# Attention and feed-forward block on one core: two slots between scores and transposes, and one projection for keys and values

**Trace summary.** The page is one execution under the profiler, slowest core; times in us unless marked ns, Lnnn a source line. Parts: engine busy times, 40 slices in busy tenths (PEclk is TensorE's granted clock), DMA queues, the critical chain, the costliest instruction groups (busy, mean ns, idle before and its releaser), DMA issues.

```text
span 431.9 us, 11215 instructions
## 1 busy us (share of the span) xinstructions
PE 392.9 (91%) x3500; PEld 351.0 (81%) x3500; DVE 305.2 (71%) x1052; ACT 287.2 (66%) x873; POOL 333.4 (77%) x401
## 2 busy tenths in 40 slices
PE   5686987979999999999899999999999999798995
PEld 5675876959789987989799987998798979677985
DVE  2578996666876788577876788487866786556554
ACT  3385797667784878477875878478856795467122
POOL 4269737688996899769987899779976999578243
PEclk9578998989999999999999999999999999969999
DMA  6482331000000100010100110010000010000000
GB/s 209 172 307 99 105 117 29 25 2 2 27 3 11 41 27 0 0 49 0 27 0 12 36 27 0 0 49 27 0 0 24 0 27 2 26 0 26 2 25 26
DMA packets 13036, 16.86 MB, mean 39 GB/s; under 512 B 2384, under 2 KB 11344, under 8 KB 12880
## 3 DMA queue, kind: packets, MB, share of 16 engines
q1 hardware_dynamic: 12432, 15.78, 11.2%
q10 hardware_dynamic: 576, 0.73, 0.5%
HBM read 14.41 MB, written 2.10 MB: 38 GB/s over the span
## 4 chain that ended last, share of the span: by engine, by line
PE 58%; POOL 16%; DVE 12%; issue 9%; ACT 2%; DMA 2%; DVEq 0%; POOLq 0%; SPq 0%; ACTq 0%
PE G_ps L1120 12%; PE G_ps L1122 10%; PE G_ps L1121 10%; PE O_ps L1251 8%; PE S_ps L1217 8%; PE T_ps L1232 7%; POOL score L528 5%; POOL score L489 4%; POOL y_l L519 3%; DVE score L943 2%; DMA scratch<-in_wq 2%; DVE pT L967 2%; POOL x_rs L493 1%; DVE o_l L973 1%; DVE x_st L916 1%
## 5 line engine op out<-in xcount | busy, mean ns | idle before, releaser
L657 ACT ACTIVATE score<-score,neg_max 128x129 f32<-128x129 f32 (+1 forms) x256 | 113.4, 446 | 18.1 <-DVE neg_max L943 17.1
L489 POOL TENSOR_TENSOR score<-maskrow,bias 128x386 f32<-128x386 f32 x128 | 120.6, 963 | 3.6 <-PE T_ps L1232 1.9
L528 POOL TENSOR_SCALAR score<-score,rdenom 128x128 f32<-128x128 f32 x112 | 91.6, 828 | 22.1 <-DVE rdenom L951 21.6
L943 DVE CUSTOM_DVE_ANT_0 score<-S_ps,score 128x129 f32<-128x129 f32 (+1 forms) x256 | 76.3, 353 | 39.8 <-PE S_ps L1217 21.0
L666 ACT ACTIVATE score<-score,rdenom 128x128 f32<-128x128 f32 (+1 forms) x128 | 51.1, 448 | 35.1 <-DVE rdenom L951 35.1
L1232 PE MATMUL T_ps<-ident,score 128*128 128x128 f32 x384 | 55.3, 282 | 17.6 <-POOL score L528 13.2
L1232 PEld LDWEIGHTS T_ps<-ident,score 128*128 128x128 f32 x384 | 43.8, 144 | 22.5 <-issue 21.4
L1251 PE MATMUL O_ps<-pT,v_live 128*64 128x256 f32 (+1 forms) x512 | 52.0, 348 | 0.0
L657 ACT ACTIVATION_READ_ACCUMULATOR score<-score,neg_max 128x1 f32 x256 | 48.2, 188 | 0.0
L1217 PE MATMUL S_ps<-k_h,q_h 64*128 64x130 f32 (+1 forms) x256 | 43.4, 335 | 5.2 <-DVE neg_max L943 3.0
L1251 PEld LDWEIGHTS O_ps<-pT,v_live 128*64 128x64 f32 x512 | 33.5, 144 | 16.2 <-issue 6.5
(11 more groups left out here) (113 smaller groups left out, 1147.0 us busy)
## 6 DMA issues: line engine op xcount, KB each, us to landing
xs<-in_x SPq DMA_DIRECT2D x8, 256.0 KB, 3.0
scratch<-in_q SPq DMA_DIRECT2D x4, 512.0 KB, 3.5
scratch<-in_s SPq DMA_DIRECT2D x4, 512.0 KB, 4.8
scratch<-in_x SPq DMA_DIRECT2D x8, 256.0 KB, 2.7
out_rows<-out_sb SPq DMA_DIRECT2D x16, 128.0 KB, 1.7
bias<-in_bias_rows SPq DMA_DIRECT2D x1, 1544.0 KB, 7.5
scratch<-in_wo SPq DMA_DIRECT2D x2, 512.0 KB, 3.6
bias<-in_bias_rows SPq DMA_DIRECT2D x1, 772.0 KB, 10.6
```

Of the source, the lines that this page charges most:

```text
L489: g.tensor_tensor(score[:, h % RING, :], maskrow[:, :], bias[:, h, :], ALU.subtract).then_inc(score_bias, 1)
L528: i = g.tensor_scalar(score[:, s, c:c + w], score[:, s, c:c + w], rdenom[:, s, qt:qt + 1], None, ALU.mult)
L657: a.activation(score[:, s, c:c + w], score[:, s, c:c + w], ACT.Exp, bias=neg_max[:, s, qt:qt + 1], scale=-1.0, accum_out=denom[:, s, qt:qt ...
L943: v.tensor_tensor_reduce(out=score[:, s, c:c + w], in0=S_ps[i][:, s0:s0 + w], in1=score[:, s, c:c + w], scale=1.0, scalar=3.0e38, op0=ALU. ...
```

**Timings so far.**

- time, median of 3 runs: 431.85 us (431.21 to 433.22)
- the profiled execution: 433.66 us, its span 431.9 us
- mean granted TensorE clock: 0.964
- TensorE (PE) busy: 392.9 us, 91% of the span
- GpSimd (POOL) busy: 333.4 us, 77%
- VectorE (DVE) busy: 305.2 us, 71%
- ScalarE (ACT) busy: 287.2 us, 66%
- chain of waits, by engine: PE 58%, POOL 16%, DVE 12%, issue 9%, ACT 2%, DMA 2%

**Reference program.**

```python
xn = layernorm(x, g_in)
q = (xn @ Wq).reshape(b, n, H, DH).transpose(0, 2, 1, 3) * scale
kv = xn @ Wkv
k, v = (kv[..., :DH], kv[..., DH:])          # 64 wide each, one for all heads
k = jnp.concatenate([nk, k], axis=1)
v = jnp.concatenate([nv, v], axis=1)
sim = jnp.einsum('bhid,bjd->bhij', q, k) + bias
...                                           # causal mask, mask of valid keys
attn = jax.nn.softmax(sim, axis=-1)
out = jnp.einsum('bhij,bjd->bhid', attn, v)
out = layernorm(out.transpose(0, 2, 1, 3).reshape(b, n, INNER) @ Wo, g_out)
...
y = jax.nn.silu(layernorm(out) @ w1 + fc1_bias)
return x + out + 0.5 * (y @ w2 + fc2_bias)
```

**Patch.** The transposes of a pair stand two slots behind its scores, and the scaling of its exponentials and the reciprocals one slot behind. The values products move to even slots, the output projection and what follows it one slot later. The timetable of jobs is laid out anew for this. Keys and values come from one product with the 128 columns of `wkv` as weights, in slot 6: its 128 x 256 result (keys on partitions 0 to 63, values on 64 to 127) goes with a bias (minus the null value on the value half) to the buffer `kvT`. In slot 7 ScalarE and VectorE split the key half of `kvT` into high and low parts, once for each half of the partitions. The values come to `v_live` by two more TensorE transposes of `kvT`, set beside those of pair 1. The buffer `v_next`, the extra copy of the key columns in `wkv` and the separate last pairs go. Row 2 is taken out of the loop.

```diff
 STEADY = [
-    (0, "A", "F1", 2, 2, 0), (0, "B", "Q", 3, 0, 1), (1, "A", "F1", 3, 2, 2), (1, "B", "X", 0, -1, 0),
-    (2, "A", "W", 0, 1, 1), (3, "A", "Q", 0, -1, 2), (3, "A", "W", 1, 1, 0), (3, "B", "F2", 0, 2, 1),
-    (4, "B", "Q", 1, -1, 2), (5, "A", "F2", 1, 2, 0), (5, "A", "HT", 0, 1, 1), (6, "A", "F1", 0, 1, 2),
-    (6, "B", "Q", 2, -1, 0), (7, "A", "KV", 0, -1, 1), (7, "A", "F1", 1, 1, 2)]
+    (0, "A", "F1", 1, 2, 1), (0, "B", "Q", 3, 0, 2), (1, "A", "F1", 2, 2, 0), (1, "B", "F1", 3, 2, 1),
+    (1, "B", "X", 0, -1, 2), (2, "B", "Q", 0, -1, 0), (3, "A", "W", 0, 1, 1), (3, "B", "Q", 1, -1, 2),
+    (4, "A", "W", 1, 1, 0), (5, "A", "F2", 0, 2, 1), (5, "B", "Q", 2, -1, 2), (6, "A", "KV", 0, -1, 0),
+    (6, "B", "HT", 0, 1, 1), (7, "A", "F2", 1, 2, 2), (7, "B", "F1", 0, 1, 0)]
 SPECIAL = {
 
     -1: [(0, "A", "X", 0, -1, 0), (0, "A", "KV", 0, -1, 1), (0, "A", "Q", 0, -1, 2)],
...
         (3, "B", "Q", 0, -1, 2), (4, "A", "BT", 0, 0, 0), (4, "B", "Q", 1, -1, 2),
         (5, "B", "Q", 2, -1, 0), (6, "B", "KV", 0, -1, 1)],
 
-    B - 1: [(0, "A", "F1", 2, 2, 0), (0, "B", "Q", 3, 0, 1), (1, "A", "F1", 3, 2, 2), (2, "A", "W", 0, 1, 1),
-            (2, "B", "W", 1, 1, 0), (3, "A", "F2", 0, 2, 2), (3, "B", "F2", 1, 2, 1), (5, "A", "HT", 0, 1, 0),
-            (6, "A", "F1", 0, 1, 2), (6, "A", "F1", 1, 1, 1), (7, "A", "F1", 2, 1, 0), (7, "B", "F1", 3, 1, 2)],
-
-
-    B: [(2, "A", "W", 0, 1, 1), (3, "A", "W", 1, 1, 2), (3, "B", "F2", 0, 2, 0), (4, "B", "F2", 1, 2, 1),
-        (5, "A", "HT", 0, 1, 0), (PAIRS, "A", "F1", 0, 1, 2), (PAIRS, "A", "F1", 1, 1, 1),
-        (PAIRS, "A", "F1", 2, 1, 0), (PAIRS, "A", "F1", 3, 1, 2), (PAIRS, "A", "F2", 0, 1, 1),
-        (PAIRS, "A", "F2", 1, 1, 0)],
+    B - 1: [(0, "A", "F1", 1, 2, 1), (0, "B", "Q", 3, 0, 2), (1, "A", "F1", 2, 2, 0), (1, "B", "F1", 3, 2, 1),
+            (3, "A", "W", 0, 1, 2), (3, "B", "W", 1, 1, 0), (4, "A", "F2", 0, 2, 1), (5, "A", "F2", 1, 2, 2),
+            (6, "A", "HT", 0, 1, 1), (6, "B", "F1", 0, 1, 0), (7, "A", "F1", 1, 1, 2), (7, "B", "F1", 2, 1, 1)],
+
+
+    B: [(0, "A", "F1", 3, 2, 0), (3, "A", "W", 0, 1, 1), (3, "A", "F2", 0, 2, 2), (3, "B", "W", 1, 1, 0),
+        (6, "A", "F2", 1, 2, 2), (7, "A", "HT", 0, 1, 1), (PAIRS, "A", "F1", 0, 1, 0), (PAIRS, "A", "F1", 1, 1, 2),
+        (PAIRS, "A", "F1", 2, 1, 1), (PAIRS, "A", "F1", 3, 1, 0), (PAIRS, "A", "F2", 0, 1, 2),
+        (PAIRS, "A", "F2", 1, 1, 1)],
     B + 1: []}
...
-                    if not (isinstance(b, int) and b < 2):
-
-                        pool.wait_ge(out_ready, TT * (b - 1))
-                    else:
-                        pool.wait_ge(b2_half, 1)
+                if not (isinstance(b, int) and b < 2):
+
+                    pool.wait_ge(out_ready, TT * (b - 2) + t + 1)
...
+                    if pair_runs(b, p - 1) and not odd_on_vector(b, p - 1):
+                        normalise_odd(b, p - 1)
...
-                    for kind, j, c, _ in jobs_b(b, p - 1):
-                        if kind == "F1":
-                            y_low(j, c)
-                    if attends(b) and not (isinstance(b, int) and b == 0):
-                        normalise_odd(b, p)
-                    for kind, j, c, _ in jobs_a(b, p):
...
-                    if not first:
-
-                        act.wait_ge(scores_done, H * c)
-                    a.activation(k_h[:, 1:C1], G_ps[bank][:, 0:N], ACT.Copy).then_inc(k_hi, 1)
+                    if first:
+                        act.wait_ge(kv_zero, 1)
+                        act.wait_ge(kv_biased, 1)
+                    else:
+
+                        act.wait_ge(trans_done, PAIRS * (c - 1) + 2)
+
+                        act.wait_ge(k_ready, c)
+                    a.activation(kvT[:, :], G_ps[bank][:, 0:N], ACT.Identity,
+                                 bias=kv_bias[:, :]).then_inc(kvT_done, 1)
+
+            def high_keys(c):
+
+                act.wait_ge(kvT_done, c + 1)
+                if not (isinstance(c, int) and c == 0):
+
+                    act.wait_ge(scores_done, H * c)
+                for r in (0, DH):
+                    i = a.activation(k_h[r:r + DH, 1:C1], kvT[0:DH, :], ACT.Copy)
+                i.then_inc(k_hi, 1)
...
+                if p == 1:
+
+                    if not (isinstance(b, int) and b == 0):
+                        act.wait_ge(pv_done, COUPLES * b)
+                    a.activation(v_live[:, 0, :], T_ps[0][:, N + P + DH:N + 2 * P], ACT.Copy).then_inc(v_ready, 1)
...
-                if isinstance(b, int) and b == B:
-                    last_pairs()
-                for p in steps(b):
+                for p in range(PAIRS):
                     late, early = jobs_b(b, p - 1), jobs_a(b, p)
 
-                    if p % 2 == 0 and pair_runs(b, p - 3) and inside(b, 0, B - 1):
+                    if p % 2 == 1 and pair_runs(b, p - 4):
                         o_high(b, p // 2 - 2)
                     for kind, j, c, bank in late:
                         if kind in ("X", "Q", "KV", "HT"):
                             high(kind, j, c, bank)
                         if kind == "F1":
                             hidden(j, c)
+                    if pair_runs(b, p - 1):
+                        normalise_even(b, p - 1)
+                    if p == PAIRS - 1 and inside(b, 0, B - 2):
+                        high_keys(b + 1)
                     if attends(b):
                         exponentials(b, p)
                     for kind, j, c, _ in late:
...
                             high(kind, j, c, bank)
                         if kind == "F1":
                             hidden(j, c)
-                    if pair_runs(b, p - 1):
-                        even_transposed(b, p - 1)
-                    if attends(b):
-                        normalise_even(b, p)
+                    if pair_runs(b, p - 2):
+                        even_transposed(b, p - 2)
...
+            def low_keys(c):
+
+                dve.wait_ge(k_hi, c + 1)
+                for r in (0, DH):
+                    i = v.tensor_tensor(k_l[r:r + DH, 1:C1], kvT[0:DH, :], view(k_h[0:DH, 1:C1]), ALU.subtract)
+                i.then_inc(k_ready, 1)
...
-            def take_values(b):
-
-                if not (isinstance(b, int) and b == 0):
-                    dve.wait_ge(pv_done, COUPLES * b)
-                dve.wait_ge(kv_ready, b + 1)
-                v.tensor_copy(v_live[:, :, :], v_next[:, :, :]).then_inc(v_ready, 1)
...
                     late, early = jobs_b(b, p - 1), jobs_a(b, p)
                     if p == 1 and inside(b, 0, B - 2):
                         x_norm(b)
-                    if p == 2 and attends(b):
-                        take_values(b)
+                    if pair_runs(b, p - 1):
+                        denominators(b, p - 1)
                     if inside(b, 1, B):
-                        if p == 3:
+                        if p == 4:
                             attention_norm(0, b)
-                        if p == 4:
+                        if p == 5:
                             attention_norm(1, b)
-                        if p == 5:
+                        if p == 6:
                             h_norm(0, b)
                             h_norm(1, b)
                     if attends(b):
                         shift(b, p)
-
-                    if p % 2 == 0 and pair_runs(b, p - 3) and inside(b, 0, B - 1):
+                    if p == PAIRS - 1 and inside(b, 0, B - 2):
+                        low_keys(b + 1)
+                    if odd_on_vector(b, p - 1):
+                        normalise_odd(b, p - 1)
+
+                    if p % 2 == 1 and pair_runs(b, p - 4):
                         o_low(b, p // 2 - 2)
                     for job in late + early:
                         low(*job)
...
                     if p == 0 and inside(b, 0, B - 2):
                         x_statistics(b)
                     if inside(b, 1, B):
-                        if p == 3:
+                        if p == 4:
                             h_statistics(0, b)
-                        if p == 4:
+                        if p == 5:
                             h_statistics(1, b)
-                    if pair_runs(b, p - 1):
-                        odd_transposed(b, p - 1)
-                    if attends(b):
-                        denominators(b, p)
-                        if isinstance(b, int) and b == 0:
-                            normalise_odd(b, p)
+                    if pair_runs(b, p - 2):
+                        odd_transposed(b, p - 2)
...
-                        three(bank[:, 0:N], wk_h[:, kd, :], wk_l[:, kd, :], xT_h[:, kd, :], xT_l[:, kd, :],
-                              kd == 0, kd == KD - 1)
-                    for t in range(TT):
-                        rows = slice(t * P, (t + 1) * P)
-                        for kd in range(KD):
-                            last = three(bank[:, N + t * DH:N + (t + 1) * DH], xT_h[:, kd, rows],
```

(93 more changed lines are left out.)

7 lines of the change are left out of this document (1 added, 6 removed).

**After the run.** Change in run time: +11.6%.

The change makes the kernel slower: 482.13 us (480.15 to 484.78) beside 432.18 us (431.21 to 433.22), a ratio of 1.116 (95% interval 1.110 to 1.122). The profiled execution took 480.15 us, its span 478.3 us, 46.4 us more than the span before.

A forecast was written before the change was run, and what follows sets the result against it. The prediction took TensorE to set the pace: 431.85 - 7.5 (matmuls) - 9 (idle time at the transposes) + 2 (drain), about 417.5 us. It predicted 418 us, range 409 to 427.

The forecast's parts named there:

- the sign of the distance: Transposes two slots and scaling one slot behind the scores: said to cut TensorE's softmax waits, 9 of 15.5 us.
- TensorE bounds the steady rows, so what frees it is gained: Between 145 and 192 us: TensorE busy 45.44 of 47 us at full clock, GpSimd next with 41.14.
- Twelve small matmuls go, two transposes come, 1.0 us a row: KV job: 1.25 us of value matmuls go, two transposes of about 0.11 us come; net 8 us for eight rows.
- the split is in time in the steady rows: Keys split in two steps in slot 7, with some 4 us of matmuls behind it before the next row's scores.
- the 7.5 us of this term: KV job's matmul saving over eight rows, put at 7 to 8 us as the first row's may be lost.
- Two slots take the softmax waits off the transposes, 9 us: TensorE's waits at the transposes for the softmax of the pair just scored: 9 of 15.5 us should go.
- Nothing else moves on TensorE's path: Unstated, on TensorE: the sum has only terms for matmuls, idle time at the transposes and the drain.
- The granted clock stays: Unstated, on TensorE: full granted clock was cited between 145 and 192 us, and the sum has no clock term.
- The drain costs 2 us: End of the run: pipeline drains one slot later, behind the last scores, with little to fill TensorE; 2 us added.
- The strongest way to the other side: the score ring comes free a slot later, GpSimd falls behind, 440 us: Four-pair score ring: 56 slots each wait 0.4 us for the bias, adding 22 us; chance of slower overall 0.08.

**Why the prediction was wrong.**

It said about 418 us, 14 us less than before; the kernel took 482.1 us, 50 us more.

**The main cause is the new timetable of TensorE's jobs, which leaves TensorE to wait for splits of ScalarE and VectorE.** In the steady rows (2 to 6, which run all jobs) TensorE stands idle for 4.3 to 5.9 us each, where it was 0.9 to 1.6 us, and in the row that was looked at it works at half clock for 5.6 us behind the longest wait. With another timetable for these rows, and nothing else touched, the changed kernel took 462.8 us, and the rows 49.0 us on average instead of 52.9 (47.2 before the change). With the joint projection and the old distance of one slot, the old timetable takes 435.2 us and the new one 509.2 us, so the timetable (with the norms and the output projection one slot later, the keys split a slot behind their product and a new order of the last rows, which go with it) costs some 74 us there. The distance of two slots gives back 27 us of them: 482.1 us. The two figures hold in this order only: the new timetable is made for two slots, and the old timetable with two slots was not run. The prediction had the sign of the distance right for the waits that it aims at, and the timetable at no cost.

Point by point:

- *TensorE bounds the steady rows, so what frees it is gained.* Right for the kernel before (45.44 of 47 us busy at full clock), and the reason why the new waits cost in full. What was left out is that TensorE was full only because independent work stood between a job and its input: 6.9 us of it between X and Q 0.
- *Twelve small matmuls go, two transposes come, 1.0 us a row.* The work was sized right: 1.05 us of busy time in a row. The step from work to time was wrong. With the joint projection alone, its product still in slot 7, the kernel took 435.2 us, 0.8% more: the keys, split from the buffer in halves, came 1.42 us late for the next row's scores. In the whole change, with the product in slot 6, the split is in time in the steady rows, as the prediction had it, but comes 4.0 us late at the end of row 0. With the old projection put back into the changed kernel the time stayed, 481.1 us in a single run, so the 7.5 us of this term were gained in neither.
- *Two slots take the softmax waits off the transposes, 9 us.* Right in mechanism: with the new timetable and one slot these waits are 45.4 us, with two slots 5.6 us, and before the change they were 13.2 us (those on GpSimd alone). The size was put too high: all idle time ahead of the transposes fell from 17.6 to 12.4 us, 5.2 instead of 9, as TensorE now waits there for ScalarE and VectorE to copy earlier transposes out (4.0 and 1.6 us). The term was not wrong in its sign; it was small beside what came with it.
- *Nothing else moves on TensorE's path.* This step, unsaid in the sum, is where it failed. The diff puts X at the end of slot 1, and Q 0, which needs X, in slot 2 with no other job between them. X must first be split by ScalarE (high part) and VectorE (`xT_l`, the low part), which takes 5.2 us after the change and took 5.0 us before it. Before, TensorE had 6.9 us of other work in that time, now it has less than 2 us. So it waits 2.9 us for `xT_l`, 5.9 us in a row with the smaller waits, where it was 1.6 us before. With one F1 job put between the two the wait fell to 1.1 us, though the split was no faster (5.9 us). The Trainium skill, "PSUM — Partial Sum Buffer", Engine vs sequencer instructions, says that the queues of ScalarE, VectorE and GpSimd are strict first in, first out; the timelines agree: ScalarE stood idle for 1.15 us ahead of F1's tanh while X, ready for over 2 us, stood behind it in the list.
- *The granted clock stays.* Also unsaid. It was 1.00 in a steady row before and is 0.90 to 0.97 in one now, with 0.50 in the 5.6 us behind the long wait, which adds about 2.4 us to the row shown. With useless transposes in the wait, more work, the steady rows took 1.7 us less each and the kernel 477.6 us, 4.5 us less.
- *The drain costs 2 us.* It is a term that was mis-sized: last row and drain took 8.9 us longer. They take 97.7 us with one slot too, and 84.2 us with the old timetable and the joint projection, so this is again the timetable (here of the last rows, with the norms and the output projection a slot later) and not the deeper pipeline. Which of its jobs does it was not isolated.
- *The strongest way to the other side: the score ring comes free a slot later, GpSimd falls behind, 440 us.* The direction came true, the mechanism did not. GpSimd is busy 40.2 of 53.3 us in a row, TensorE waits less for it than before (5.6 for 13.2 us), and so does VectorE for the bias that it fills into the ring (8.2 for 18.7 us). The chain of waits has GpSimd on 41% of the span, but such a chain goes back along an engine's own list where nothing else released an instruction; moving a single F1 job, with nothing changed for GpSimd, made the kernel 14 us faster, and another timetable 19 us (462.8 us).

What the distance does cost is in row 0: 54.5 us with two slots, 47.2 us with one, at the same table. There few jobs fill TensorE, the granted clock of the row falls to 0.72 (0.86 with one slot), and TensorE waits 4.4 us for the low part of a Q (0.4 us with one slot), 4.0 us for the keys' and 2.4 us for prepared weights. The row is 7.3 us longer than with one slot.

What stays open: why rows 2 to 6 keep 49 us in the best timetable tried, where 47.2 us is the old kernel's. Its waits are seen (`q_l`, `hT_l`, the shift, GpSimd's scaling, 0.6 to 1.1 us each), but no run took them away; and the same for the last row, which took 97.7 to 98.1 us in the five kernels with the new tables but 94.7 us in the changed one. Row 1 has 4.4 us of idle time ahead of an F1 job for which the profile shows nobody who ended it. How the old timetable fares with two slots is open too.

**What to carry to other kernels.**

When a diff moves jobs in a timetable of several in-order engines, take each job that moved, find its input, and hold the work that lies between the two on the consuming engine (here 6.9 us before, under 2 us after) against the time that the input takes through the engines that make it (5 us both times); a gain in the job itself or in one wait is no forecast until that is done. A job whose input is fresh needs an independent job ahead of it. And where TensorE is full at full clock, price a new wait above its length: here 4.3 us more of waits in a row brought about 2.4 us of time lost to half clock behind them.

**What the runs showed of the hardware.**

The clock was granted at half behind two short waits of 1.1 and 0.7 us with 1.5 us of work between them: in the kernel with filler work the six transposes behind them took 1.51 us instead of 0.85, in all five steady rows. Behind the same two waits in the changed kernel they took 1.31, 0.85, 0.85 and 1.51 us in rows 3 to 6, so such waits do not bring it down each time. In row 0 of the changed kernel 32 small matmuls took 7.03 us behind a wait of 2.38 us, and 3.79 us in the kernel before, where no wait stood ahead of them:

```profile
43.33 7.03 PE L1169 MATMUL G_ps<-col_sb,scratch 128*128 128x64 f32 x32 [2.38 <-DVE scratch L994]
```

Twenty useless transposes in each of six rows made the kernel faster (1.101 instead of 1.116 times the time before). And ScalarE's copy over 64 partitions was no cheaper than one over 128: the high part of the keys took 0.37 us in one operation of 128 x 256 before, and takes 0.42 us for each of the two halves of 64 x 256 now. The two also differ in their source, TensorE's result bank before and the buffer `kvT` now, so the 0.05 us between them is not put down to the partitions.
